# A four-layer graph network: the first layer's weight products taken at the nodes instead of at the sums, and the set-up made one block

## The chip, the cores and the metric

The kernel runs on one core of one Trainium2 chip. The metric is the device time of one launch in microseconds (us). The kernel before takes 3699.18 us, the median of 3 runs (3698.42 to 3700.94). Lower is better.

## The reference

There are 3125 nodes with 256 features, and 53,125 edges sorted by destination: 25,000 random edges both ways and one self-loop per node. Each of four layers has the form x = x + layer(relu(layernorm(x))). The first layer is the one that the change touches:

```
src = node_in[edge_src]                       # (E, 256): s0 = 64 scalars, s1 = 64 vectors of 3
a0, a1 = edge_attr[:, 0:1], edge_attr[:, 1:4]
out0 = alpha * ((s0*a0) @ w_00 + (1/sqrt 3) * einsum('eim,em,io->eo', s1, a1, w_11))
out1 = alpha * (einsum('ei,io,em->eom', s0, w_01, a1) + einsum('eim,io->eom', s1*a0, w_10))
msg_rad = silu(edge_len_emb @ fc_w1 / sqrt 10) * c @ fc_w2 / 8      # one number per edge
agg = segment_sum(concat(out0, out1) * msg_rad, edge_dst) / 4
```

The message is linear in the source row, with four coefficients per edge (a0 and the three of a1, each times msg_rad). So the 64 x 64 weights can be applied to the per-destination sums, to the source nodes, or to every edge. The second layer is an edge perceptron whose messages are averaged per node, with a 512-wide hidden layer, the third an eight-head attention, and the fourth a weighted sum with a two-layer perceptron.

## The kernel before

Nodes lie in 25 windows of 128. Edges are cut into 440 tiles of up to 128 edges, each tile within one destination window. Each engine has its own queue and program; semaphores order them, and a `Block` ends with all engines together. The order in each queue is written out by hand.

**Set-up, three blocks.** The first (L270 to L338) loads all inputs and weights: SP issues lengths, attributes, edge weights, sources, destinations, x; ScalarE's queue issues the small weights. It ends only when all have landed. The second (L405 to L572) counts edges per window on VectorE (L415, 24 counts), turns the counts into a plan (L424 to L453, with three small products on TensorE), and then runs the radial network in 9 blocks over 12 rounds, three steps deep: round `it` transposes lengths of block it (L513), multiplies block it-1 by fc_w1 (L522, six 512-column products into six PSUM banks, silu on ScalarE at L544), and block it-2 by fc_w2 (L531, 24 two-column products). Beside them run the layer norm of x (statistics L471, `combine` L347), and ScalarE's `rows0` (L549: two activations per window, four windows a round) that fills `tab0`, 256 columns per node. VectorE then lays the weights out (L485) and SP stores the edge records of 7 words. The third (L603 to L664) holds a path for unsorted edges, which is not entered, and clears the sums `acc0` with two memsets (L633, L663).

**First edge stage** (L739 to L811). Per tile n: SP loads the edge records; GpSimd gathers 128 source rows from `tab0` by an indirect DMA into a ring of eight (`gather_rows`, L684); VectorE makes the one-hot of local destinations (L776), and for even tiles its first scaled copy (L778); ScalarE makes the other scaled copies (L750); TensorE multiplies four scaled one-hots with the rows, 256 and three times 128 columns (L807, L810), and the plain one-hot with a column of ones for the degree (L811); VectorE adds the 641 sums to the window's place in `acc0` (L768), with the window number held in a register, eight of them loaded for every eight tiles (`window_values`, L691). Up to four tiles are between VectorE and TensorE.

**p0** (L819 to L862). Per window: ScalarE copies the sums (L824), TensorE transposes five blocks (L833), VectorE copies them (L853), TensorE multiplies by the 640 x 256 weight layout (L841), VectorE adds to x (L858) and takes the statistics for the next layer norm (L860).

**Later stages.** n1 (L890 on) is the second layer's node stage, which starts with `combine` (L909) while GpSimd clears `acc` (L882). The second edge stage (L1023 on) gathers 512-column rows. The third layer's attention stage gathers at L1328 and has VectorE operations with both inputs in SBUF. The last edge stage (L1710 to L1744) keeps its sums in four PSUM slots: `windows_in_slots` (L701) seeds each slot on ScalarE, waits until a window's last tile is done, and keeps it; TensorE (L1733) adds into the slot with start=False, and takes both the count to wait for and the slot from two register tables (`slots_of_tiles`, L696).

Of the kernel before, what the change touches and what calls it, by code (L numbers as in the profile page):

```python
# [25 lines left out]
P = 128  # L26
N, D = 3125, 256
E = 53125
# [15 lines left out]
REC = 7  # L44
SRC, DST, EWT, COEF = 0, 1, 2, 3
A0 = 5 * P
ACCW = A0 + 4
# [3 lines left out]
SLOPE = 0.2  # L51
C_RAD = float(np.float32(1.679177) / 8.0 / np.sqrt(2.0 * MUL) / 4.0)
# [98 lines left out]
def gnn_kernel(nc, x, src, dst, attr10, attr4, ew, w00, w11, w01, w10, fc1, fc2, W1, b1, W2, b2,  # L151
               gW, att_s, att_d, gbias, ggam, gbet, eps3, w1, b31, g1, be1, w2, b32, g2, be2, out):
    with ExitStack() as ctx:
# [8 lines left out]
        tab0 = nc.dram_tensor("tab0", (N, D), F32, kind="Internal").ap()  # L162
# [8 lines left out]
        acc0 = accf[:, 0:NW * ACCW].rearrange("p (w f) -> p w f", f=ACCW)  # L171
# [7 lines left out]
        h0 = edges[:, 0:NW * D].rearrange("p (w f) -> p w f", f=D)  # L179
        wp = sb("wp", [P, NT + 1])  # L180
        w128 = wp[:, 1:]
        plan = sb("plan", [P, NT + 32], I32)
        first = plan[0:1, 0:NT]
        win = plan[32:33, :]
        go = plan[64:65, 0:NT]
        slot = plan[96:97, 0:NT]
        ends = plan[64:65, NT:NT + NW]
        unsorted = sb("unsorted", [P, 1], I32)
        idx = sb("idx", [P, U], I32)
        co = sb("co", [P, U, 4])  # L190
        c0t = sb("c0t", [P, U])
        oh = sb("oh", [P, U, P])
        ohk = sb("ohk", [P, 2, 4, P])
        stage = sb("stage", [P, 2, ACCW])
        turned = sb("turned", [P, 2, A0])
# [10 lines left out]
        epsc = sb("epsc", [P, 1])  # L206
        wts = sb("wts", [P, 5 * D + 16])
# [56 lines left out]
        s_in = sem("a_inputs"); s_fc = sem("a_radial_weights"); s_set = sem("a_set"); s_w0 = sem("l0_weights")  # L264
# [4 lines left out]
        wB = wts[:, 0:5 * D].rearrange("p (t f) -> p t f", t=5)  # L269
        w0raw = stage[:, :, :]  # L270

        with nc.Block() as block:
            @block.sync
            def _(sp):

                sp.wait_ge(s_set, 5)
                sp.dma_start(a10[:, 0:EC * RB], attr10.rearrange("(p j) c -> p (j c)", p=ER)).then_inc(s_in, 16)
                sp.dma_start(a4, attr4.rearrange("(p j) c -> p (j c)", p=ER)).then_inc(s_in, 16)
                sp.dma_start(ewn, ew.rearrange("(p j) -> p j", p=ER)).then_inc(s_in, 16)
                sp.dma_start(srci, src.rearrange("(p j) -> p j", p=ER)).then_inc(s_in, 16)  # L280
                sp.dma_start(dsti, dst.rearrange("(p j) -> p j", p=ER)).then_inc(s_in, 16)
                sp.dma_start(nxti[0:ER - 1, :], dst[1:1 + (ER - 1) * EC].rearrange("(p j) -> p j", p=ER - 1)).then_inc(s_in, 16)
                sp.dma_start(nxti[ER - 1:ER, 0:EC - 1],
                             dst[1 + (ER - 1) * EC:E].rearrange("(p j) -> p j", p=1)).then_inc(s_in, 16)
                sp.dma_start(xs[:, 0:NW - 1, :], by_window(x)).then_inc(s_in, 16)
                sp.dma_start(xs[0:LAST, NW - 1, :], x[(NW - 1) * P:N, :]).then_inc(s_in, 16)
                sp.wait_ge(s_in, 9 * 16)

            @block.scalar
            def _(act):  # L290

                act.wait_ge(s_set, 5)
                for j in range(6):
                    act.dma_start(fw1[20 * j:20 * j + 10, j, 0:MUL], fc1).then_inc(s_fc, 16)
                    act.dma_start(fw1[20 * j + 10:20 * j + 20, j, MUL:P], fc1).then_inc(s_fc, 16)
                act.dma_start(fw2[0:MUL, 0:1], fc2).then_inc(s_fc, 16)
                act.dma_start(fw2[MUL:P, 1:2], fc2).then_inc(s_fc, 16)

                for h in range(2):
                    for k, w in enumerate((w00, w11, w01, w10)):  # L300
                        act.dma_start(w0raw[MUL * h:MUL * (h + 1), 0, MUL * k:MUL * (k + 1)], w).then_inc(s_w0, 16)
                act.wait_ge(s_fc, 14 * 16)
                act.wait_ge(s_w0, 8 * 16)

            @block.vector
            def _(dve):
                dve.memset(a10[:, EC * RB:], 0.0).then_inc(s_set, 1)
                dve.memset(fw1, 0.0).then_inc(s_set, 1)
                dve.memset(fw2, 0.0).then_inc(s_set, 1)
                dve.memset(xs[:, NW - 1, :], 0.0).then_inc(s_set, 1)  # L310
                dve.memset(nxti, N).then_inc(s_set, 1)
                dve.memset(ones[:, :], 1.0)
                dve.memset(c128, 128.0)
                dve.memset(wB, 0.0)
                dve.memset(zz, 0.0)
                dve.memset(epsc[:, :], EPS)
                dve.memset(padr, 0.0)
                dve.memset(wp[:, 0:1], -1.0)
                dve.memset(win[0:1, 0:NT + 2 * U], 0)
                dve.memset(recn, 0.0)  # L320
                dve.memset(blkT, 0.0)
                dve.memset(cnt[:, 0:1], 0.0)
                dve.memset(cnt[:, NW:NW + 1], float(EC)).then_inc(s_dve, 1)
                dve.wait_ge(s_dve, 1)
                dve.memset(padr[:, DST:DST + 1], FAR)
                dve.wait_ge(s_p, 4)
                dve.tensor_copy(iota_n[:, :], iota_i[:, :])
                dve.tensor_copy(tile_f, tile_i).then_inc(s_dve, 1)
                dve.wait_ge(s_dve, 2)
                dve.tensor_scalar(i128, tile_f, 128.0, None, ALU.mult)  # L330

            @block.gpsimd
            def _(pool):
                pool.iota(iota_i[:, :], [[1, P]], base=0, channel_multiplier=0).then_inc(s_p, 1)
                pool.iota(tile_i, [[1, NT]], base=0, channel_multiplier=0).then_inc(s_p, 1)
                pool.memset(ident[:, :], 0.0).then_inc(s_p, 1)
                pool.wait_ge(s_p, 3)
                pool.affine_select(out=ident[:, :], in_=ident[:, :], compare_op=ALU.not_equal, fill=1.0,  # L338
                                   base=0, pattern=[[-1, P]], channel_multiplier=1).then_inc(s_p, 1)
# [37 lines left out]
        s_clr = sem("cleared")  # L377
        s_tab = sem("table_stored")
        s_h0 = sem("l0_rows")
        s_wl = sem("l0_weights_laid")  # L380

# [5 lines left out]
        assert nB % 2 == 1 and (nB - 3) * 4 == NW - 1  # L387

        def has(it, lag):
            return not isinstance(it, int) or 0 <= it - lag < nB  # L390

        def over_blocks(eng, step, after={}):


            for it in range(3):
                step(it, it % 2)
                if it in after:
                    after[it]()
            with eng.Fori(1, nB // 2) as i:
                step(i * 2 + 1, 1)  # L400
                step(i * 2 + 2, 0)
            for it in range(nB, nB + 3):
                step(it, it % 2)

        with nc.Block() as block:  # L405
            @block.vector
            def _(dve):
                ch = Chain(dve, s_dve, at=2)
# [1531 lines left out]
```

## Time and profile before

| | |
|---|---|
| median of 3 runs | 3699.18 us |
| the profiled execution | 3710.09 us |
| its span, first to last instruction | 3708.2 us |
| TensorE busy, mean granted clock | 2967.0 us (80%), 0.828 |
| VectorE, ScalarE, GpSimd busy | 2540.2, 1689.6, 1710.5 us |
| DMA | 332.00 MB, mean 90 GB/s |

| stretch | from, to (us) |
|---|---|
| set-up | 0 to 241 |
| first edge stage | 241 to 884 |
| p0 | 884 to 957 |
| n1 | 957 to 1088 |
| last edge stage | 2983 to 3548 |

The trace gives each instruction with its start and duration, and for an idle engine what released it. "issue" means that the engine waited for nothing that the profile shows. A product in float32 leaves two records for the weight load and two for the product. Records of products are pipelined, so their durations overlap; the distance between starts is the rate.

### The profile page before, as it was taken

What the parts mean: (1) busy time and instruction counts of PE and PEld (TensorE: products, weight loads), DVE (VectorE), ACT (ScalarE), POOL (GpSimd) and SP (SyncE); (2) the same over time, 40 slices, a digit from 0 to 9 for tenths busy, and PEclk for the clock granted to TensorE, in tenths of its full rate; (3) what the DMA queues carried; (4) which work ended last, traced back from release to release, by engine and by line L of the source; (5) the groups of instructions that cost most, each with busy time, mean ns of one, the idle gap of its engine ahead of it and who ended that gap; (6) DMA issues with size and microseconds to landing.
All of it is one profiled execution on the core that took longest, in us unless ns stands there. A gap on an engine that the chain in (4) does not pass through costs nothing. (4 is left out here: it accounts for less than half of the span.)

```text
span 3708.2 us, 70131 instructions
## 1 busy us (share of the span) xinstructions
PE 2967.0 (80%) x13288; PEld 2143.4 (58%) x13344; DVE 2540.2 (69%) x6939; ACT 1689.6 (46%) x5249; POOL 1710.5 (46%) x1771
## 2 busy tenths in 40 slices
PE   1959999999789999999976899899999046555676
PEld 0759999998434444444465777677777034444434
DVE  4138888886558888888875888888888822222347
ACT  0437777775345555555524555665555210000015
POOL 0026666662115555555404454545542067777710
PEclk9769999999999999999987666766665576787788
DMA  2023333332225555555512222222222033333321
GB/s 78 23 59 96 96 96 96 92 92 43 83 90 150 154 150 150 153 152 150 136 47 88 68 67 68 69 69 69 67 67 43 16 118 102 104 103 105 104 34 35
DMA packets 194220, 332.00 MB, mean 90 GB/s; under 512 B 94171, under 2 KB 118978, under 8 KB 193908
## 3 DMA queue, kind: packets, MB, share of 16 engines
q0 software_dynamic: 98560, 290.27, 28.2%
q1 hardware_dynamic: 94558, 40.94, 4.1%
q14 instruction: 48, 0.39, 0.0%
q8 instruction: 14, 0.23, 0.0%
q10 hardware_dynamic: 1040, 0.16, 0.0%
HBM read 307.24 MB, written 23.99 MB: 89 GB/s over the span
## 5 line engine op out<-in xcount | busy, mean ns | idle before, releaser
L684 POOL DMA_INDIRECT edges<-tab,edges x1320 | 1248.5, 946 | 966.2 <-DVE stage L1050 206.1
L750 ACT ACTIVATE big<-oh,co 128x128 f32<-128x128 f32 x1540 | 490.4, 389 | 139.8 <-DVE oh L776 126.1
L1733 PE MATMUL ps<-edges,oh 128*128 128x256 f32 x880 | 327.4, 551 | 251.3 <-issue 250.4
L1733 PEld LDWEIGHTS ps<-edges,oh 128*128 128x128 f32 x880 | 249.0, 290 | 329.6 <-issue 274.5
L1719 DVE TENSOR_SCALAR oh<-iota_n,edges 128x128 f32<-128x128 f32 x440 | 165.1, 379 | 400.3 <-PE ps L1733 375.4
L810 PEld LDWEIGHTS ps<-edges,big 128*128 128x128 f32 x2640 | 365.1, 192 | 22.7
L768 DVE TENSOR_TENSOR acc<-acc,ps 128x641 f32 x440 | 361.5, 822 | 11.3 <-PE ps L811 8.3
L810 PE MATMUL ps<-edges,big 128*128 128x128 f32 x2640 | 366.5, 275 | 0.0
L807 PE MATMUL ps<-edges,big 128*128 128x256 f32 x880 | 301.2, 424 | 71.4 <-DMA edges<-tab,edges 37.6
L1055 DVE TENSOR_TENSOR acc<-acc,ps 128x512 f32 x440 | 298.2, 678 | 2.2 <-PE ps L1078 1.4
L1529 PEld LDWEIGHTS ps<-stage,big 128*128 128x128 f32 x880 | 216.7, 326 | 81.0 <-ACT stage L1370 55.6
L1743 ACT ACTIVATE acc<-ps 128x256 f32<-128x256 f32 x25 | 9.6, 383 | 543.1 <-PE ps L1733 543.1
L1091 PE MATMUL ps<-big,ohk 128*128 x825 | 251.3, 381 | 4.6 <-ACT ohk L1037 1.8
L1409 DVE TENSOR_TENSOR acc<-tmp,ps 128x264 f32 x440 | 188.0, 427 | 83.2 <-PE ps L1524 67.6
L1328 POOL DMA_INDIRECT edges<-tab,edges x152 | 151.9, 999 | 188.5 <-PE ps L1524 133.8
L1091 PEld LDWEIGHTS ps<-big,ohk 128*128 128x128 bf16 x880 | 85.3, 97 | 253.8 <-issue 249.5
L1078 PE MATMUL ps<-turned,oh 128*128 128x512 f32 x440 | 231.4, 608 | 0.0
L1078 PE MATMUL ps<-stage,oh 128*128 128x512 f32 x440 | 225.3, 594 | 1.2 <-DVE acc L1055 1.2
L1529 PE MATMUL ps<-stage,big 128*128 128x16 f32 x880 | 193.0, 350 | 36.5 <-ACT stage L1370 36.5
L1033 ACT ACTIVATE stage<-stage 128x512 f32<-128x512 f32 x220 | 138.6, 630 | 168.6 <-DVE stage L1050 168.6
L1328 POOL DMA_INDIRECT acc<-tab,edges x144 | 144.4, 1003 | 140.6 <-PE ps L1524 130.5
L776 DVE TENSOR_SCALAR oh<-iota_n,edges 128x128 f32<-128x128 f32 x440 | 131.2, 298 | 109.1 <-PE ps L811 106.0
(283 smaller groups left out, 6180.2 us busy)
## 6 DMA issues: line engine op xcount, KB each, us to landing
edges<-tab,edges POOLq DMA_INDIRECT x1472, 2.8
edges<-rec_d SPq DMA_DIRECT2D x440, 3.5 KB
tab<-edges SPq DMA_DIRECT2D x24, 256.0 KB, 2.0
tab<-big SPq DMA_DIRECT2D x24, 132.0 KB
xs<-in_x SPq DMA_DIRECT2D x1, 3072.0 KB
x_d<-xs SPq DMA_DIRECT2D x1, 3072.0 KB
tab<-big SPq DMA_DIRECT2D x3, 1024.0 KB
xs<-x_d SPq DMA_DIRECT2D x1, 2560.0 KB
```

Of the source, the lines that this page charges most:

```text
L684: pool.indirect_dma_start(ring[:, u, 0:width], None, table, bass.IndirectOffsetOnAxis(reci[:, n, SRC:SRC + 1], 0)).then_inc(s_g[u], 16)
L750: last = act.activation(ohc[:, u % 4, k, :], oh[:, u, :], ACT.Copy, scale=co[:, u, k:k + 1])
L768: dve.tensor_tensor(a, a, p, ALU.add).then_inc(s_acc, 1)
L807: mm(ps[:, b, 0:D], k[:, 0, :], h, start=True, stop=True)
L810: mm(o_, k[:, m, :], h4[:, 0:m + 1:m, :], start=True, stop=True)
L1055: dve.tensor_tensor(a, a, ps[:, 4 + u % 4, :], ALU.add).then_inc(s_acc, 1)
L1078: nc.tensor.matmul(ps[:, 4 + u % 4, :], oh[:, u, :], hidden_rows[u % 4], start=True, stop=True).then_inc(s_q, 1)
L1091: last = nc.tensor.matmul(ps[:, 2 + u % 2, :], oht1[:, u % 2, :], one(part[:, bass.ds(state["w"][u], 1), :]), start=(k == 0), stop=(k == 2))
L1328: pool.indirect_dma_start(ring2[b][:, u, :], None, tab2, bass.IndirectOffsetOnAxis(reci[:, n, SRC:SRC + 1], 0)).then_inc(s_g2[b], 16)
L1409: dve.tensor_tensor(a, tmp[:, :], ps[:, 6 + u % 2, 0:GQ], ALU.add).then_inc(s_acc, 1)
L1529: last = nc.tensor.matmul(ps[:, 4, 16 * u:16 * u + 16], oh2[b][:, u, :], fl[:, 16 * u:16 * u + 16], start=True, stop=True)
L1733: nc.tensor.matmul(one(ps[:, bass.ds(state["slot"][u], 1), 0:D]), oh[:, u, :], ring[:, u, 0:D], start=False, stop=True, skip_group_check=T ...
```

## The change

The first layer's weights are applied to the normed node rows, in the set-up: `tab0` now holds 512 columns per node, eight blocks of 64: the node's row times w_01, w_10 (three components), w_00, and w_11 / sqrt 3 (three components). The edge stage adds into four of these blocks per coefficient and so builds the 256 output columns directly, 256 + 3 x 128 product columns per tile as before. The sums lie in PSUM slots like those of the last edge stage, seeded with x, so that a kept slot is the new x. p0 goes, and with it `acc0` and its clearing.

The set-up is one block. Destinations are loaded first; counts, statistics and `combine` run before the rounds, the plan runs within rounds 0 and 1, and in each round three windows are normed, transposed, multiplied, kept, and stored. The radial products use three PSUM banks in place of six. Loops over rounds and tiles are written out in place of hardware loops. A record has 8 words (7 before).

In the first edge stage VectorE makes all four scaled one-hots in one operation, and plain ones in bf16 for four tiles at a time; ScalarE only seeds and keeps windows; TensorE loads window numbers and computes count and slot from them. The last edge stage uses the same functions. n1 takes its statistics itself.

```diff
-REC = 7
+REC = 8
+TW = 8 * MUL
 # set-up, TensorE
+                def turn(w):
+                    pe.wait_ge(s_h0, w + 1)
+                    wait_at_least(pe, s_k0, w - 1)
+                    for k in range(2):
+                        last = nc.tensor.transpose(ps[:, 4 + w % 2, P * k:P * (k + 1)], stage[:, w % 2, P * k:P * (k + 1)], ident[:, :])
+                    last.then_inc(s_t0, 1)
+                def products(w):
+                    if w == 0:
+                        pe.wait_ge(s_wl, 1)
+                    pe.wait_ge(s_k0, w + 1)
+                    wait_at_least(pe, s_u0, w)
+                    ha, hb = turned[:, w % 2, 0:P], turned[:, w % 2, P:D]
+                    mm(ps[:, 6, 0:3 * MUL], ha, wB[:, 0:3 * MUL], start=True, stop=True)
+                    mm(ps[:, 6, 7 * MUL:TW], ha, wB[:, 3 * MUL:4 * MUL], start=True, stop=True)
+                    mm(ps[:, 6, 3 * MUL:7 * MUL], hb, wB[:, 4 * MUL:TW], start=True, stop=True).then_inc(s_m0, 1)
+                def nodes(w):
+                    if w < NW:
+                        turn(w)
+                    if 0 < w <= NW:
+                        products(w - 1)
...
+                    for j in range(6):
+                        if has(it, 1):
...
+                            wait_at_least(pe, s_silu, m * 6 + j - HBANKS + 1)
+                            mm(ps[:, 1 + (m * 6 + j) % HBANKS, :], fw1[:, j, :], blkT[:, m % 2, :],
+                               start=True, stop=True).then_inc(s_h, 1)
+                        if j % 2:
+                            nodes(3 * it + j // 2)
 # set-up, ScalarE
+                def keep(w):
+                    act.wait_ge(s_m0, w + 1)
+                    wait_at_least(act, s_st0[w % 4], 16 * (w // 4))
+                    act.activation(ring[:, w % 4, :], ps[:, 6, :], ACT.Copy).then_inc(s_u0, 1)
+                for it in range(ROUNDS):
+                    for q in range(6):
+                        if has(it, 1):
...
+                            act.activation(hid[:, m % 2, 512 * q:512 * (q + 1)], ps[:, 1 + (m * 6 + q) % HBANKS, :], ACT.Silu,
+                                           scale=float(1.0 / np.sqrt(10.0))).then_inc(s_silu, 1)
+                        if q % 2:
+                            w = 3 * it + q // 2
+                            if w < NW:
+                                rows0(w)
+                            if 0 < w <= NW:
+                                keep(w - 1)
 # set-up, VectorE, before the rounds
+                dve.wait_ge(s_dst, 48)
...
+                for w in range(NW):
+                    if w == 0:
+                        dve.wait_ge(s_x0, 6 * 16)
+                    dve.bn_stats(st[:, w, :], xs[:, w, :]).then_inc(s_bn, 1)
+                combine(dve, 0, D)
 # the block for unsorted edges
-                dve.memset(accf[:, 0:CLEARED], 0.0).then_inc(s_clr, 1)
-                pool.memset(accf[:, CLEARED:NW * ACCW], 0.0).then_inc(s_clr, 1)
 # both edge stages in slots
+        def windows_of_tiles(n):
+            return nc.values_load_multi_w_load_instructions(win[0:1, bass.ds(n + U, U)], engines=PE_ONLY)[1]
+        def in_slot(pe, s_begun, w):
+            pe.wait_ge(s_begun, (w & 31) + 1)
+            return bass.ds(w & (SLOTS - 1), 1)
+        def zero_slots(s_zeroed):
+            for k in range(SLOTS):
+                nc.tensor.matmul(ps[:, k, :], zerob[:, 0:P], zerob[:, 0:1].to_broadcast([P, HID]),
+                                 start=True, stop=True).then_inc(s_zeroed, 1)
 # first edge stage, VectorE
+                def prepare(m):
+                    dve.wait_ge(s_rec, (m // U + 1) * (16 * U))
+                    dve.tensor_copy(reci[:, m:m + 4, SRC], rec[:, m:m + 4, SRC]).then_inc(s_idx, 1)
...
+                    dve.tensor_tensor(ohb[:, b:b + 4, :], iota_n[:, :].rearrange("p (a n) -> p a n", a=1).to_broadcast([P, 4, P]),
+                                      rec[:, m:m + 4, DST:DST + 1].to_broadcast([P, 4, P]), ALU.is_equal).then_inc(s_ohb, 1)
+                for n in range(NT):
+                    wait_at_least(dve, s_mm, n + 1 - KD)
+                    dve.scalar_tensor_tensor(ohc[:, n % KD, :, :], iota_n[:, :].rearrange("p (a n) -> p a n", a=1).to_broadcast([P, 4, P]),
+                                             rec[:, n, DST:DST + 1],
+                                             rec[:, n, COEF:COEF + 4].rearrange("p (c o) -> p c o", o=1).to_broadcast([P, 4, P]),
+                                             ALU.is_equal, ALU.mult).then_inc(s_oh, 1)
+                    if n % 4 == 1 and n + 3 < NT:
+                        prepare(n + 3)
 # first edge stage, TensorE
+                    bank = one(ps[:, in_slot(pe, s_begun, ws[u]), :])
+                    k, to, rows8 = ohc[:, n % KD], by_block(bank[:, 0:D], 4), by_block(ring[:, u, :], 8)
+                    mm(to, k[:, 0, :], rows8[:, 1:8:2, :], start=False, stop=True, skip_group_check=True)
+                    for m in range(3):
+                        mm(to[:, m:4:3 - m, :], k[:, 1 + m, :], rows8[:, 0:3 + 2 * m:2 + 2 * m, :],
+                           start=False, stop=True, skip_group_check=True)
+                    mm(bank[:, D:D + 1], ohb[:, n % BD, :], onesb[:, :], start=False, stop=True,
+                       skip_group_check=True).then_inc(s_mm, 1)
 # n1, VectorE
-                combine(dve, nm, D)
+                norm_stats(dve, nm, xs)
```

## Rows read from the trace of the kernel before

**Rows 1.** Busy time by stretch: us, PE, PEld, DVE, ACT, POOL, clock, DMA share, GB/s

```profile
300.00:880.00 580.00, 547.93 (x4051) 522.80 (x4050) 475.19 (x1313) 453.68 (x1521) 381.44 (x404) 1.00 0.38 94
...
1200.00:1400.00 200.00, 190.85 (x678) 84.47 (x692) 169.84 (x346) 102.79 (x231) 108.80 (x116) 1.00 0.52 151
```

**Rows 2.** Waits, 250 to 870 us: who waited for whom, total, times, longest

```profile
DVE oh L776 <- PE ps L811: 106.0, 53, 2.1
```

**Rows 3.** Timeline, first edge stage, one tile: start, us, engine, line, names, count

```profile
702.73 0.68 PE L807 MATMUL ps<-edges,big 128*128 128x256 f32 x2
...
703.24 0.83 PE L810 MATMUL ps<-edges,big 128*128 128x128 f32 x6
...
703.91 0.28 PE L811 MATMUL ps<-ones,oh 128*128 128x1 f32 x2
...
704.05 0.68 PE L807 MATMUL ps<-edges,big 128*128 128x256 f32 x2
```

**Rows 4.** Timeline, the ends of the first edge stage and the start of n1

```profile
241.34 58.26 SPq L735 DMA_DIRECT2D edges<-rec_d  x64
...
883.49 0.82 DVE L768 TENSOR_TENSOR acc<-acc,ps 128x641 f32 x1 [0.80 <-PE ps L811]
...
957.09 10.28 DVE L353 TENSOR_SCALAR mean<-mean 128x25 f32<-128x25 f32 x1
```

**Rows 5.** Line L691, loads of registers: duration ns min/median/max, first and last

```profile
L691 DVEq TENSOR_LOAD <-plan x112: 1846/1856/1879, 247.5 to 1853.3; - x112
L691 PEldq TENSOR_LOAD <-plan x55: 587/593/613, 1087.3 to 1839.1; - x55
```

**Rows 6.** Costliest groups of the page: count | busy us, mean ns | idle before, releaser

```profile
L684 POOL DMA_INDIRECT edges<-tab,edges x1320 | 1248.5, 946 | 966.2 <-DVE stage L1050 206.1
...
L1328 POOL DMA_INDIRECT edges<-tab,edges x152 | 151.9, 999 | 188.5 <-PE ps L1524 133.8
```

**Rows 7.** Timeline of the set-up

```profile
50.35 0.38 DVE L409 CAST acc<-big 125x425 f32<-125x425 int32 x1 [40.28 <-PEq L272]
...
68.96 0.06 DVE L422 MEMSET acc<- 125x1 f32 x1
...
80.86 0.41 DVE L458 COPY acc<-big 125x480 f32<-125x480 f32 x1
...
92.58 6.02 DVE L471 BATCH_NORM_STATS2 st<-xs  x13
...
101.35 0.18 DVE L362 TENSOR_SCALAR nbias<-nbias 128x25 f32<-128x25 f32 x1
...
214.38 0.21 DVE L466 TENSOR_SCALAR acc<-ps 125x48 f32<-125x48 f32 x1 [10.33 <-PE ps L531]
...
232.96 6.77 DVE L633 MEMSET acc<- 128x8050 f32 x1 [14.40 <-issue]
```

**Rows 8.** Timeline of one radial block

```profile
160.74 1.07 PE L513 MATMUL ps<-ident,acc 125*120 125x125 f32 x4
...
169.15 6.30 PE L531 MATMUL ps<-acc 128*125 128x2 f32 x48
169.35 0.60 ACT L544 ACTIVATE acc<-ps 128x512 f32<-128x512 f32 x1 [0.26 <-PE ps L522]
...
170.17 0.71 ACT L554 ACTIVATE edges<-xs,nbias,rstd  x1
...
175.31 1.07 PE L513 MATMUL ps<-ident,acc 125*120 125x125 f32 x4
```

**Rows 9.** Busy time by stretch, the attention stage's start

```profile
1995.00:2005.00 10.00, 7.53 (x35) 6.79 (x34) 4.50 (x17) 6.44 (x15) 7.56 (x9) 0.50 0.39 108
```

**Rows 10.** Line L1906: duration ns min/median/max

```profile
L1906 DVE SCALAR_TENSOR_TENSOR xs<-big,xs x5: 1491/1491/1493, 3682.5 to 3700.4; 128x1280 f32<-128x1280 f32 x5
```

**Rows 11.** Timeline, the last eight tiles of the last edge stage

```profile
3538.60 0.95 POOL L684 DMA_INDIRECT edges<-tab,edges  x1 [0.30 <-issue]
...
3540.69 5.70 PE L1733 MATMUL ps<-edges,oh 128*128 128x256 f32 x14 [6.22 <-issue]
```

More of the change, by code:

```diff
@@ L268, in gnn_kernel @@
         s_recw = sem("b_record_store"); s_recr = sem("b_records_ready")
[L269 to L339, printed above, removed]
@@ L375, in gnn_kernel @@
         hn = big[:, 0:NW * D].rearrange("p (w f) -> p w f", f=D)
[L377 to L380, printed above, removed]
         nB = EG // EB
-        assert nB % 2 == 1 and (nB - 3) * 4 == NW - 1
+        ROUNDS = nB + 3
+        HBANKS = 3
         def has(it, lag):
[L390 to L403, printed above, removed]
@@ L453, in _ @@
[L453 to L458 removed]
+                for w in range(NW):
+                    if w == 0:
+                        dve.wait_ge(s_x0, 6 * 16)
+                    dve.bn_stats(st[:, w, :], xs[:, w, :]).then_inc(s_bn, 1)
@@ L463, in step @@
+                    for part in beside.get(it, ()):
+                        part()
                     if has(it, 3):
@@ L488, in _ @@
-                put(0, 1, 0, 3, 1.0)
-                put(1, 0, 1, 3, 1.0)
-                put(1, 1, 2, 3, 1.0)
-                for m in range(3):
-                    put(2 + m, 0, m, 2, 1.0)
-                    last = put(2 + m, 1, None, 1, float(np.float32(1.0 / np.sqrt(3.0))))
-                last.then_inc(s_wl, 1)
-                dve.wait_ge(s_wl, 1)
+                dve.wait_ge(s_plan, 4)
             @block.tensor
             def _(pe):
-                pe.wait_ge(s_plan, 1)
-                nc.tensor.matmul(ps[:, 7, 64:64 + NW + 2], ones[0:ER, :], cnt, start=True, stop=True).then_inc(s_planp, 1)
@@ new lines, in nodes @@
+                def nodes(w):
[3 more added lines that the diff above has]
+                        products(w - 1)
+                pe.wait_ge(s_p, 4)
+                pe.wait_ge(s_plan, 1)
+                mm(ps[:, 7, 64:64 + NW + 2], ones[0:ER, :], cnt, start=True, stop=True).then_inc(s_planp, 1)
+                for it in range(ROUNDS):
+                    if it == 1:
+                        pe.wait_ge(s_plan, 2)
+                        mm(ps[:, 7, 64:64 + NT], dlb[0:NW, :], Mt[0:NW, :], start=True, stop=True).then_inc(s_planp, 1)
@@ new lines, in _ @@
+            @block.tensor
+            def _(pe):
+                mm = nc.tensor.matmul
+                zero_slots(s_zeroed)
+                for n in range(NT):
+                    u = n % U
+                    if u == 0:
+                        ws = windows_of_tiles(n)
+                    pe.wait_ge(s_oh, n + 1)
+                    if n % 4 == 0:
+                        pe.wait_ge(s_ohb, n // 4 + 1)
+                    pe.wait_ge(s_g[u], g0 + 16 + n // U * 16)
+                    bank = one(ps[:, in_slot(pe, s_begun, ws[u]), :])
[6 more added lines that the diff above has]
+                       skip_group_check=True).then_inc(s_mm, 1)
```

444 lines of the change are left out of this document (208 added, 236 removed).

## The prediction

> **What bounds the kernel now.** I read the busy time by stage first [rows 1]. In the first edge stage (L739 to L811, 440 tiles) TensorE is busy 548 us of 580 at the full clock (granted 1.00). Its grid says which wait ends last: VectorE's one-hot waits for TensorE's last product 106 us in all, so the two run in a ring, with TensorE as its slowest member [rows 2]. One tile on TensorE takes 1.325 us, from L807 at 702.73 to the next at 704.05 [rows 3]: 0.51 for the 256-column product, 0.67 for three of 128 columns (0.223 each), 0.14 for the 1-column degree product. The stage runs from the first record load at 241.34 to the end of the last addition at 884.3 [rows 4], so 643 us, 1.46 per tile. The excess over 1.325 comes in steps of eight tiles: VectorE loads eight window numbers into registers in 1.86 us [rows 5], and TensorE then waits. Behind it stands GpSimd: a gather costs 0.95 us and 0.30 of issue, 1.25 per tile [rows 6, 11]. Ahead of the stage lies the set-up, in order of time [rows 7]: VectorE has nothing to do until the last input lands at 50.35, counts, lets the radial blocks begin at 80.86, and the last block ends at 214.38. A block takes 14.57 us (160.74 to 175.31), TensorE without a gap: 8.4 for transposes and six 512-column products, 6.2 for 24 two-column ones [rows 8].
>
> **The change, part by part** (bounds in brackets).
>
> *Set-up starts earlier.* Destinations are now the first three DMAs, and the counts wait for them alone. I take 7.5 us for their landing (VectorE's own memsets end at about 10 now, fewer precede; between 4 and 25, since nothing shows when these three landed). The counts took 50.35 to 68.96, less two copies of 0.4 that move: 17.8, to 25.3. Now 25 statistics follow at 0.46 each (13 in 6.02 [rows 7]): 36.9. Combining took from 98.6 to 101.5 [rows 7]: 39.8. Weights and iota casts, some 1.6: 41.4 against 80.86 now, **-39.5** (-20 to -43). The plan's waits, 12 us ahead of the blocks before, are now inside them (next item).
>
> *The node products enter the blocks.* 25 windows, three a round. Each adds on TensorE two 128-column transposes and 192 + 64 + 256 columns: by [rows 3] 0.3 + 1.0 at the full clock, 2.6 at half. It also adds a stall. The order on ScalarE is silu q=1, then both halves of `rows0(w)`, and on TensorE product j=1, then `turn(w)`, which waits for that `rows0`. Silu starts at 169.35 when its product is done, `rows0` ends at 170.17 + 0.71, so 1.53 later [rows 8]; with 0.2 of pipeline ahead and 0.1 of semaphore the stall is 1.85. Behind the waiting transpose stand the products of j=2 and 3 and so ScalarE's next silu: nothing runs beside it. A round at the full clock is then 14.6 + 3 x 3.15 = 24; wholly at half it is 1.3 + 10.2 + 10.2 + 3 x 4.45 = 35. TensorE at 75% busy in the second attention stage's start ran at a granted 0.50, its lower level 1.2 GHz [rows 9], so gaps do cost clock; the blocks of before mix both levels. I take 27: 12.4 more in 8.33 rounds is 103, plan waits (two products in round 1, each behind a vector chain) 8, less about 1.5 for round 0, which has no radial work: **+109.5** (+83 to +177).
>
> *Tail of set-up.* 214.38 to 241.34 holds the record store and two memsets of 6.8 in parallel [rows 4, 7]. The memsets go, the store grows by 8/7 (about 1.7): **-5** (-7 to -2). The 25 table stores (256 KB) leave SP during the blocks, one per 5 to 9 us, hidden by TensorE.
>
> *First edge stage.* TensorE per tile: the same 256 + 3 x 128 columns, the degree product now bf16: 1.14. ScalarE's scalings (1540) and VectorE's 641-column additions go; VectorE gets one 4 x 128 operation. Its nearest row is 1.49 us for 1280 elements [rows 10], so about 0.7, plus a quarter of a like one for the bf16 one-hots and of two 0.2 us ones: 0.95, hidden by the gather. Eight window numbers cost TensorE one load of 0.59 [rows 5] in place of 1.86 on VectorE: 1.14 + 0.07 = 1.21, under GpSimd's 1.25. So the gather binds: 440 x 1.25 + 13 (6.6 until the first gather, 6 behind the last) = 563. Against it: in the attention stage, where VectorE's long operations have two SBUF inputs, a gather takes 999 ns in the mean against 946 elsewhere [rows 6]. Here such operations are 0.7 long instead of 0.42 and fill a like share or more: expected waiting goes with the square of the length, 0.05 to 0.15 per tile. I take 0.10: 1.35 x 440 + 13 = 607, **-36** (563 to 721: -80 to +78; the far end is the first rival).
> The Trainium skill (SBUF — State Buffer, section "SBUF: two separate sides") says that VectorE with two SBUF inputs, against a GpSimd operation that reads SBUF, takes the shared port for its whole instruction and the other blocks. By that the new operation, 0.7 us in each 1.25, would put off a gather by up to its whole length, to 1.95 a tile; the trace agrees in direction, with 53 ns in the mean [rows 6].
> Rows are now 2 KB, 256 KB in 1.35 us or 194 GB/s. The second edge stage moves such rows too, at 151 GB/s and a DMA share of 0.52 [rows 1]; scaled, 0.67, so the landing hides within the ring of eight. Record loads already run ahead of their use.
>
> *The stage after it (p0, L819 to L862) goes.* From 884.3 to 956.6, half a microsecond ahead of L353 [rows 4]: **-72**. Its cover does not matter: nothing else ran.
>
> *Next node stage.* 25 statistics (11.6 us) now stand ahead of its combining. But the tensor_scalar at L353 there took 10.28 us [rows 4], held until 967.4 by GpSimd's clearing of `acc`, which starts with the stage. The statistics fill that hole: **+1.6** (0 if they also run beside it; +12 if the memset holds them up as well).
>
> *Last edge stage.* TensorE idles 6.2 us while it loads 16 numbers, with checks, ahead of its last eight tiles, and starts them only when the last gather is 2.1 us old [rows 11]. With one unchecked load, the last eight products are no longer held by the loads (some 6 us), and the hitch of the same kind at each earlier eight goes (some 5 us: the gathers took 3538.6 - 2983.8 = 554.8 for 439 steps, 6 over 1.25 each): **-11** (-13 to 0).
>
> Sum: -39.5 + 109.5 - 5 - 36 - 72 + 1.6 - 11 = **-52.4**. The profiled execution took 3710.1 (span 3708.2), so 3657.7; it was 0.3% slower than the median of the runs, 3699.2, from which the same difference gives **3647**.
>
> **Rivals.**
> 1. *TensorE's instruction queue binds the first edge stage (slower).* 18 array records a tile, some eight register operations for slots and addresses, four waits. The two-column products go at 6.30 us for 48 loads and 48 products, at most 0.065 per record [rows 8]. 18 x 0.065 + 8 x 0.055 = 1.61 a tile, 721 us, +78 in place of -36: 3761. It decides from 1.47 a tile on. Against: if a product's records leave the queue as one, it is near 1.0. Chance 0.12.
> The Trainium skill (TensorE: Matmul & The Clock Gate, section "Step-by-step: what each phase is for") gives about 62 ns per matmul where the sequencer's own code decodes it; 18 of these would be an estimated 1.12 us before the register work, the same side.
> 2. *The shared port costs a gather half the operation (0.35).* 1.60 a tile, 717: 3757. For it, two inputs in SBUF; against, 53 ns in the trace. Chance 0.08.
> 3. *The set-up stays at half clock.* Round 35: +67 more, 3714. For it [rows 9]; against, the blocks of before recover within each round. Chance 0.15.
> 4. *Both hidden terms are kind:* round 24, gather 1.25: -27 - 44 = 3576. Chance 0.25.
> 5. *No gain from wider rows* (landing grows until tiles take 1.46 as now): 3647 + 36 = 3683. Against: share 0.67. Chance 0.05.
>
> **How the numbers follow.** Forecast 0.35 (own range 3605 to 3690). The 80% range must reach rival 4 and, above, rival 3 and part of 1 and 2: **3575 to 3735**. A measurement tells 0.2%, 7.4 us. Slower: rivals 1 and 2 whole (0.20), most of 3 (3714 is 15 above; with its spread 0.09 of its 0.15 is slower): with the forecast's own tail taken into account, 0.27. Same 0.06. Faster 0.67.
>
> **What would show it.** Right: first block near 41, rounds of about 27 with idle before the node transposes ended by ScalarE's `rows0`; gathers 1.35 apart with TensorE under 95% busy in the first edge stage and gather records longer than 946 ns; node stage starting straight after it; last edge stage 11 us shorter. Wrong: TensorE idle there ended by "issue" (rival 1), gather records of 1.3 us (2), a granted clock of 0.5 over the set-up (3), gathers at 1.25 throughout (4).

## The result, and the profile after

The changed kernel takes 3716.07 us in the median of 7 runs (3706.95 to 3717.68); the kernel before takes 3699.18 (3696.64 to 3703.14). The ratio is 1.0039, 95% interval 1.0027 to 1.0051: slower by 0.4%, where 1.4% faster was forecast. The profiled execution has a span of 3705.2 us, 3.0 less than that of before, since this execution was the quickest of its kernel's seven (3706.95) and that of before (3710.09) slower than all seven of its own. What follows is worked out between these two executions; the difference to the medians is taken up again under what stays open.

The head of the changed kernel's page (engines, slices, then DMA queues with packets, MB and share of 16 engines):

```profile
span 3705.2 us, 64497 instructions
PE 3067.9 (83%) x12679; PEld 2030.9 (55%) x12737; DVE 2398.8 (65%) x6245; ACT 1219.7 (33%) x3748; POOL 1746.2 (47%) x1770
...
PEclk9777999999999999999986665666666556565678
...
q8 instruction: 61, 1.00, 0.1%
q14 instruction: 134, 1.10, 0.1%
```

ScalarE lost its scalings (1689.6 us busy before, 1219.7 now). The last two rows are queues that bring the engines their own code while they run: q8 in packets of 16,384 bytes, q14 in packets of 8192. In the kernel before, they carried 14 and 48 packets. 44 of the 61 fall between 300 and 900 us, in the first edge stage, whose TensorE code is written out tile by tile now. The 134 of q14 lead to the loss.

The stages of the changed kernel, in order of time (timeline rows: start, us, engine, line; VectorE, SyncE, GpSimd, ScalarE and GpSimd again):

```profile
40.07 0.40 DVE L459 COPY acc<-big 125x480 f32<-125x480 f32 x1
...
298.21 1.06 SPq L766 DMA_DIRECT2D edges<-rec_d  x2
...
305.21 1.48 POOL L700 DMA_INDIRECT edges<-tab,edges  x1 [303.04 <-DVE edges L778]
...
901.56 0.95 POOL L700 DMA_INDIRECT edges<-tab,edges  x1 [0.30 <-issue]
...
911.06 0.18 ACT L830 ACTIVATE deg<-ps 128x1 f32<-128x1 f32 x1
...
1043.78 0.95 POOL L700 DMA_INDIRECT edges<-tab,edges  x1 [121.50 <-SPq L992]
...
1928.05 1.22 POOL L1296 DMA_INDIRECT edges<-tab,edges  x1 [43.14 <-SPq L1286]
...
2837.28 0.94 POOL L1296 DMA_INDIRECT edges<-tab,edges  x1 [2.62 <-PE ps L1492]
...
3533.08 0.95 POOL L700 DMA_INDIRECT edges<-tab,edges  x1 [0.30 <-issue]
```

Against [rows 4, 7, 11] and the same gathers in the trace of before (first of the second edge stage 1087.88, first and last of the attention stage 1975.69 and 2836.91, first of the last edge stage 2983.75 and here 2981.88):

| stretch | before, us | after, us | difference | forecast |
|---|---|---|---|---|
| start to the first radial block | 80.9 | 40.1 | -40.8 | -39.5 |
| blocks, and tail to the first record load | 160.5 | 258.1 | +97.7 | +104.5 |
| first edge stage | 643.0 | 613.0 | -30.0 | -36 |
| to the first gather of the second edge stage | 203.6 | 132.5 | -71.0 | -70.4 |
| second edge stage and the stage after it | 887.8 | 884.3 | -3.5 | 0 |
| attention stage, first to last gather | 861.2 | 909.2 | **+48.0** | none |
| to the first gather of the last edge stage | 146.8 | 144.6 | -2.2 | 0 |
| last edge stage, to its last product | 564.0 | 561.5 | -2.5 | -11 |
| rest | 160.5 | 161.8 | +1.3 | 0 |

All rows but one came within 9 us of their forecast, and these together make -51.0 for a forecast -52.4. That the sum is nearer than its rows is luck: misses of +8.5, -6.8, +6.0 and -3.5 cancel. The one row is a stage that the change does not touch.

What VectorE does there. Waits of VectorE in the attention stage, 1980 to 2850 us (line waited for, total, times, longest), first of the kernel before, then of the changed one:

```profile
DVE acc L1409 <- PE ps L1524: 65.1, 112, 2.4
...
DVE tmp L1396 <- issue: 10.8, 22, 0.6
```

```profile
DVE acc L1377 <- PE ps L1492: 62.2, 117, 1.0
DVE tmp L1364 <- issue: 50.7, 17, 3.5
```

The same line, the same operation: 17 waits with a mean of 3 us for nothing that the profile shows, where there had been short ones. The stage's loop is turned 17 times (three groups of eight tiles a turn), so it jumps back 16 times, and 16 of the 17 waits stand right behind such a jump: 3.08 to 3.48 us each, where the kernel before has 0.59 to 0.64. These waits grew by 39.9 us in all; the stage grew by 48.0. The timeline of one such place in the changed kernel, with the wait in brackets:

```profile
2176.74 0.42 DVE L1371 TENSOR_TENSOR acc<-acc 128x256 f32<-128x256 f32 x1
2180.36 0.42 DVE L1364 TENSOR_TENSOR tmp<-acc,rr 128x256 f32<-128x256 f32 x1 [3.21 <-issue]
```

and in the kernel before:

```profile
2166.40 0.42 DVE L1403 TENSOR_TENSOR acc<-acc 128x256 f32<-128x256 f32 x1
2167.42 0.42 DVE L1396 TENSOR_TENSOR tmp<-acc,rr 128x256 f32<-128x256 f32 x1 [0.59 <-issue]
```

In the changed kernel's trace the branch back to the loop's start stands just ahead of these two rows, at 2176.52; between the rows VectorE has no record of any kind, registers included, for 2.2 us. The queue q14, 1900 to 2900 us, before and after:

```profile
q14 instruction: 14, 0.11, 0.0%
```

```profile
q14 instruction: 94, 0.77, 0.2%
```

These are 80 packets of 8 KB more, five for each of the 16 jumps, which lie 50.8 us apart. In the turn that begins with this branch they start 1.0, 3.5, 6.4, 26.4 and 45.2 us behind it.

### The profile page after: what moved, and what is told of

It is laid out like the page before. It is cut to its first block and busy times, and to the rows that moved or that the text cites. A ratio compares the mean times of both kernels' runs of the same rounds, so it can differ in the third digit from the quotient of the medians.

```text
span 3705.2 us, 64497 instructions
## 1 busy us (share of the span) xinstructions
PE 3067.9 (83%) x12679; PEld 2030.9 (55%) x12737; DVE 2398.8 (65%) x6245; ACT 1219.7 (33%) x3748; POOL 1746.2 (47%) x1770
## 5 line engine op out<-in xcount | busy, mean ns | idle before, releaser
L700 POOL DMA_INDIRECT edges<-tab,edges x1320 | 1296.7, 982 | 1172.8 <-DVE edges L778 304.4
L1701 PE MATMUL ps<-edges,oh 128*128 128x256 f32 x880 | 466.3, 651 | 94.0 <-issue 35.1
L790 DVE SCALAR_TENSOR_TENSOR big<-iota_n,edges 128x512 f32<-128x512 f32 x440 | 330.0, 751 | 172.0 <-PE ps L815 167.0
L1687 DVE TENSOR_SCALAR oh<-iota_n,edges 128x128 f32<-128x128 f32 x440 | 162.8, 372 | 400.0 <-PE ps L1701 386.7
L1701 PEld LDWEIGHTS ps<-edges,oh 128*128 128x128 f32 x880 | 210.2, 289 | 350.2 <-issue 345.6
L811 PE MATMUL ps<-edges,big 128*128 128x256 f32 x880 | 302.9, 426 | 55.9 <-DVE big L790 25.6
L1296 POOL DMA_INDIRECT edges<-tab,edges x152 | 151.7, 998 | 188.6 <-PE ps L1492 133.9
L1364 DVE TENSOR_TENSOR tmp<-acc,rr 128x256 f32<-128x256 f32 x440 | 184.0, 418 | 55.0 <-issue 51.5
L1296 POOL DMA_INDIRECT big<-tab,edges x144 | 142.5, 990 | 140.7 <-PE ps L1492 133.1
L827 ACT ACTIVATE xs<-ps 128x192 f32<-128x192 f32 x25 | 8.3, 330 | 584.8 <-PE ps L815 562.7
```

The source lines that it names most:

```text
L700: pool.indirect_dma_start(ring[:, u, 0:width], None, table, bass.IndirectOffsetOnAxis(reci[:, n, SRC:SRC + 1], 0)).then_inc(s_g[u], 16)
L790: dve.scalar_tensor_tensor(ohc[:, n % KD, :, :], iota_n[:, :].rearrange("p (a n) -> p a n", a=1).to_broadcast([P, 4, P]), rec[:, n, DST:DS ...
L811: mm(to, k[:, 0, :], rows8[:, 1:8:2, :], start=False, stop=True, skip_group_check=True)
L1296: pool.indirect_dma_start(ring2[b][:, u, :], None, tab2, bass.IndirectOffsetOnAxis(reci[:, n, SRC:SRC + 1], 0)).then_inc(s_g2[b], 16)
L1364: dve.tensor_tensor(tmp[:, 0:D].rearrange("p (h c) -> p h c", c=CH), a[:, 0:D].rearrange("p (h c) -> p h c", c=CH), r8.to_broadcast([P, HE ...
L1701: nc.tensor.matmul(one(ps[:, at, 0:D]), oh[:, u, :], ring[:, u, 0:D], start=False, stop=True, skip_group_check=True).then_inc(s_q, 1)
```

## The experiments

Theory A: the change moved the place of VectorE's attention loop in its instruction stream. The loop has 321 VectorE instructions; in the built programs it begins after 840 of VectorE's instructions in the kernel before (72 modulo 128) and after 1572 in the changed one (36 modulo 128), because the first edge stage's VectorE code is written out now. A packet of 8 KB, called a piece from here on, holds 128 instructions: in the last edge stage GpSimd's code is two instructions per gather, written out, and q14 brings a packet each 80.2 us, 64 gathers of 1.25. By theory A the loop stays loaded at the one place and not at the other. Theory B: the stage is slower for another reason, TensorE's clock or a buffer that lies elsewhere.

**e1.** 72 waits ahead of the loop, whose condition holds already, so that they stop nothing; each two of them become one instruction, 36 in all.

```
                 dve.wait_ge(s_set, 4)
+                for _ in range(72):
+                    dve.wait_ge(s_set, 4)
```

> The changed kernel with 36 more instructions on VectorE, all waits that are already met, ahead of the second attention stage's loop; nothing else differs. Theory A (place of VectorE's code): in the changed kernel the loop of 321 VectorE instructions begins at another place in the instruction stream than before, touches one 8 KB piece of code more than stays loaded, and is fetched anew at each of its 17 turns, each jump back costing about 3 us. 36 more instructions put the loop where it stood in the kernel before, modulo 128 instructions of 64 bytes: fetches in the stage fall from 88 to about 12, the 3 us gaps at the jump go, the 440 gathers of that stage take 861 us in place of 909, and the time falls by 45 to 50 us to about 3668. Theory B (the stage is slower because of the granted clock, or because a buffer that it uses lies elsewhere): no change, 3716 within 4, fetches stay at 88.

Measured: 3659.63 us (3654.4 to 3664.55), ratio to before 0.987 (0.9845 to 0.9894). Gathers of the stage from first to last 862.4 us. Code and waits, 1900 to 2900 and 1980 to 2850 us:

```profile
q14 instruction: 14, 0.11, 0.0%
```

```profile
DVE acc L1377 <- PE ps L1494: 66.3, 120, 1.0
DVE tmp L1364 <- issue: 10.8, 22, 0.7
```

The 50.7 us of waits are the 10.8 of before again. 36 instructions that do nothing made the kernel 43.7 us faster, from a span of 3705.2 to 3661.5. They move no buffer, so theory B falls. The ratio of 0.987 is also what the change is worth with the loop in its old place; the forecast, 3647 of 3699, was 0.986.

**e2.** The same, with 184 waits, in the kernel before.

> The kernel before with 92 more met waits on VectorE ahead of the second attention stage's loop, which puts that loop at the place modulo 128 where the changed kernel has it. Theory A: the stage starts to fetch its code at each turn, some 80 to 90 fetches, gaps of about 3 us at the jump back, its gathers take 909 us in place of 861, and the time rises by 45 to 50 us to about 3747. Theory B: only the waits' own 2 us, 3699 to 3702.

Measured: 3749.26 us (3745.0 to 3756.85), ratio 1.0117 (1.0091 to 1.0142). Gathers 902.0 us in place of 861.2, 94 packets. Waits of VectorE:

```profile
DVE acc L1409 <- PE ps L1526: 60.3, 107, 2.4
DVE tmp L1396 <- issue: 52.8, 19, 3.4
```

So the loss also comes in a kernel that has nothing of the change.

**e6.** The control: 256 waits in the changed kernel, 128 instructions, a whole piece.

> Control for the place of the code: the changed kernel with 128 more met waits on VectorE ahead of the loop, so that the loop stands one whole 8 KB piece later, at the same place within a piece. By theory A nothing changes: some 94 fetches from 1900 to 2900 us, gathers of the second attention stage in 909 us, 3716 us plus at most the waits' own 3 us. If the gain of the 36 waits came from the waits themselves, their time or what they let go ahead (rival B2), this kernel is as fast, near 3660.

Measured: 3714.92 us (3709.52 to 3720.84), ratio 1.0031 (1.002 to 1.0042); gathers 916.1 us, 95 packets. What counts is the place modulo 128, not the waits.

**e7 and e8.** 172 and 212 waits in the changed kernel, 86 and 106 instructions.

> The changed kernel with 86 more met waits on VectorE ahead of the loop. The fetches of the changed kernel come when VectorE has done some 32, 160 and 288 of the loop's 321 instructions, so pieces begin there and the loop begins about 96 instructions into a piece. From that, with 86 more, it begins at about 54, ends before its fourth piece (54 + 321 = 375 of 384), and stays loaded: some 14 fetches, gathers of the stage in 862 us, a time near 3660. If only the exact place of the kernel before is good (rival), it is 909 us and 3716.

> As the one before with 106 in place of 86 waits: the loop begins at about 74 of a piece, reaches 11 instructions into a fourth piece (74 + 321 = 395), and by theory A is fetched anew at each turn: some 90 fetches, gathers in 902 to 912 us, a time near 3716. If up to four pieces of the loop stay loaded and something else made the changed kernel fetch, 862 us and near 3660.

Measured: gathers in 911.3 and 907.5 us, 94 packets each (3699.42 and 3698.43 us in one execution each, so the stage's length is what tells). e8 came as expected, e7 did not: I had read the start of a piece off the times of the fetches, as if a fetch came when VectorE enters a piece. With the seven counts below, it comes some 7 to 30 instructions later, so my piece boundaries were that much off.

**e9 and e10.** 56 and 120 waits, 28 and 60 instructions, to see whether the rest of the theory holds with the boundary moved.

> The changed kernel with 28 more met waits on VectorE ahead of the loop. The loop stayed loaded at 36 more and was fetched anew at 0, 86, 106 and 128 more. Theory A, its start of a piece corrected: 321 instructions lie in three pieces of 128 from 64 places out of 128 and in four from the other 64; the places that stayed loaded must then be one stretch of 64 that holds 36 and neither 0 nor 86, so it begins between 1 and 22 and ends between 64 and 85. 28 lies in it for any of these: some 14 fetches from 1900 to 2900 us, gathers of the second attention stage in 855 to 865 us, 3645 to 3665 us. If only the place of the kernel before is good: 905 to 915 us and near 3700.

> As the one before with 60 more waits, near the other end of the stretch that theory A allows (it ends between 64 and 85): 14 fetches, gathers in 855 to 865 us, 3645 to 3665 us. If the good places are a narrow stretch around 36: some 94 fetches, 905 to 915 us, near 3700.

Measured: 863.4 and 851.1 us, with 14 and 15 packets; 3666.51 and 3649.71 us in one execution each. With 28, 36 and 60 added instructions the loop stays loaded, with 0, 86, 106 and 128 it does not. All seven counts (six places modulo 128) agree with one stretch of 64 places out of 128, those from which 321 instructions lie in three pieces and not four. My reading of the five fetches: a loop of three pieces and the piece that is loaded ahead behind it make four, which fit; with a fourth piece and the one behind it there are five, and each is fetched anew in every turn.
The Trainium skill (Advanced Engine Details and Errata, section "Sequencer and Instruction Queues", under "ISA Cache") gives an engine other than TensorE 32 KB for its instructions: four pieces of 8 KB, which agrees with the seven counts. It gives lines of 16 KB and only two of them; the packets of q14 here are 8192 bytes, and 16384 only on q8, so of the line's size the trace decides otherwise for VectorE.

**e3.** The set-up's stall. Theory C: it is ScalarE's order alone. ScalarE makes the rows of window w + 1 in the slot of window w:

```
+                rows0(0)
                 for it in range(ROUNDS):
...
                             w = 3 * it + q // 2
-                            if w < NW:
-                                rows0(w)
                             if 0 < w <= NW:
                                 keep(w - 1)
+                            if w + 1 < NW:
+                                rows0(w + 1)
```

> The changed kernel with ScalarE making the rows of node window w+1 in the slot of window w, behind the keeping of the products of w-1, so that they are done a slot before TensorE's transposes wait for them. Theory C (the stall of 1.6 us per window is ScalarE's order alone): 23 stalls of 1.62 us go, the rounds of the set-up fall from 26 to about 21.5 us, the first gather comes near 268 in place of 305, and the time falls by some 37 us to about 3679. Rival D (TensorE then waits elsewhere, for VectorE's copy of the turned rows or for the hidden buffers, or the clock falls): the first gather stays above 290 and the time falls by less than 15 us. The second attention stage keeps its 909 us, since VectorE's code does not move.

Measured: 3657.56 us (3652.65 to 3663.24), ratio 0.9863 (0.9841 to 0.9885). The first gather comes at 249.50 in place of 305.21, 55.7 earlier where 37 were expected. TensorE in the changed kernel, one slot between two of the waits:

```profile
163.55 0.44 PE L490 MATMUL ps<-ident,stage 128*128 128x128 f32 x2 [1.62 <-ACT stage L572]
163.83 0.49 PE L499 MATMUL ps<-wts,turned 128*128 128x192 f32 x2
164.16 0.33 PE L500 MATMUL ps<-wts,turned 128*128 128x64 f32 x2
164.33 0.65 PE L501 MATMUL ps<-wts,turned 128*128 128x256 f32 x2
164.81 1.88 PE L532 MATMUL ps<-acc 120*128 120x512 f32 x4
168.31 0.44 PE L490 MATMUL ps<-ident,stage 128*128 128x128 f32 x2 [1.62 <-ACT stage L572]
```

and in e3:

```profile
153.03 0.44 PE L490 MATMUL ps<-ident,stage 128*128 128x128 f32 x2
...
156.07 0.44 PE L490 MATMUL ps<-ident,stage 128*128 128x128 f32 x2
```

From one transpose to the next, a slot takes 3.04 us in place of 4.76: 1.72 less, 5.2 in a round of three. But rounds fell by 6.8 us, from 25.6 (the mean of four, 122.86 to 225.2) to 18.8 (the same four). The rest is in the two-column products, whose duration follows the clock (min/median/max in ns, changed kernel and e3):

```profile
L547 PE MATMUL ps<-acc x432: 167/348/371, 95.1 to 278.1; 128*125 128x2 f32 x144
```

```profile
L547 PE MATMUL ps<-acc x432: 167/248/370, 79.9 to 222.4; 128*125 128x2 f32 x144
```

The mean granted clock over 100 to 230 us is 0.75 and 0.73, no better in e3, but it is a mean over time, idle stretches too. By their durations, more of the two-column products ran at the lower of the two levels (0.50, 1.2 GHz) with the stalls: the 48 records of a round took 8.8 to 9.7 us, and 6.7 to 7.5 in e3. Rival D falls. Of the 55.7 us, 43.7 are left between the spans (3705.2 and 3661.5): in this execution the first edge stage's gathers took 604.8 us in place of 596.3, and the attention stage's 913.4 in place of 909.2. No run shows why.

**e4.** The first edge stage: does VectorE's second SBUF input hold up GpSimd? The iota goes to an unused PSUM bank, the operation reads it there:

```
+                iota_p = ps[:, 7, 0:P]
+                dve.tensor_copy(iota_p, iota_n[:, :]).then_inc(s_ip, 1)
+                dve.wait_ge(s_ip, 1)
...
-                    dve.scalar_tensor_tensor(ohc[:, n % KD, :, :], iota_n[:, :].rearrange(...
+                    dve.scalar_tensor_tensor(ohc[:, n % KD, :, :], iota_p.rearrange(...
```

> The changed kernel with the iota row that VectorE's 512-column operation of the first edge stage reads copied into a PSUM bank first, so that this operation reads one large tensor from SBUF-side data and one from PSUM in place of two from SBUF. Theory E (two SBUF inputs on VectorE hold up GpSimd's gathers): gather records of that stage fall from 1051 ns in the mean to under 970, the step from 1.358 us to about 1.26 to 1.29, the stage from 596 to 555 to 570 us, the time by 25 to 40 us. Rival F (the long records come from the DMA queue or from 2 KB rows): records stay at 1051 ns and the time within 5 us of 3716, or it is slower if the operation itself gets longer.

Measured: 3680.24 us (3671.24 to 3683.72), ratio 0.9932 (0.9911 to 0.9953); gathers from first to last 559.3 us in place of 596.3, a step of 1.274 in place of 1.358. Groups of the first edge stage, changed kernel and then e4 (busy us, mean ns):

```profile
L700 POOL DMA_INDIRECT edges<-tab,edges x440 | 462.5, 1051 | 437.8 <-DVE edges L778 304.4 <-issue 119.1 <-PE ps L815 13.4
...
L790 DVE SCALAR_TENSOR_TENSOR big<-iota_n,edges 128x512 f32<-128x512 f32 x440 | 330.0, 751 | 172.0 <-PE ps L815 167.0 <-issue 1.4
```

```profile
L700 POOL DMA_INDIRECT edges<-tab,edges x440 | 424.8, 966 | 437.4 <-DVE edges L779 303.0 <-issue 116.2 <-PE ps L820 18.1
...
L795 DVE SCALAR_TENSOR_TENSOR big<-ps,edges 128x512 f32<-128x512 f32 x440 | 329.0, 749 | 138.7 <-PE ps L820 133.3
```

The operation is as long as it was (749 ns against 751), the gathers' own records fall from 1051 to 966 ns with the same 2 KB rows. So of the 105 ns over the 946 of [rows 6], 85 came from where the iota lay; rival F falls. The 20 ns that remain stand beside the operation that makes the plain one-hots (693 ns, once in four tiles), which still has both inputs in SBUF; that they belong together was not tested. TensorE is busy 512.4 us of the 530 from 320 to 850 in e4, so faster gathers would gain little more.
The Trainium skill's rule on the shared port (SBUF — State Buffer, section "SBUF: two separate sides") agrees in direction: two SBUF inputs hold a GpSimd operation up, one does not. That the hold is the whole instruction would allow up to 0.75 us a gather; the mean here was 0.105.

**e5.** e3 and e4 together, with 70 waits (35 instructions, since e4 adds one) ahead of the attention loop.

> The three edits of the first runs in one kernel: rows of the set-up made a slot ahead on ScalarE, the iota row of the first edge stage in PSUM, and met waits on VectorE that put the second attention stage's loop at the place of the kernel before. If the three gains add: first gather near 250, first edge stage 560 to 570 us, second attention stage 862 us, and a time of 3716 less 58, 36 and 56 = 3566, between 3555 and 3580. If they share a resource (TensorE's clock, or TensorE as the bound of the first edge stage), 3590 or more.

Measured: 3561.04 us (3558.75 to 3565.33), ratio to before 0.9618 (0.9602 to 0.9634): 3.8% faster than the kernel before, with the change's own design kept. The page's first line, and its gathers in the first edge stage:

```profile
span 3560.6 us, 64533 instructions
```

```profile
L701 POOL DMA_INDIRECT edges<-tab,edges x440 | 429.3, 976 | 381.1 <-DVE edges L780 246.6 <-issue 116.8 <-PE ps L821 17.6
```

First gather 248.5, first edge stage 563.1, attention stage 853.9 us, first to last gather, where e3, e4 and e1 had 249.5, 559.3 and 862.4: stage by stage the three gains add. So do the ratios: 1.0039 less the gains of e1, e3 and e4 gives 0.959, and 0.9618 is no further off than their intervals allow.

## Why the prediction was wrong

**Set-up starts earlier: right** (-40.8 for -39.5). The destinations landed at 9.55, 2 us later than taken, and the rest of the counts made up for it.

**Node products in the blocks: right in place and kind, close in size.** Blocks and tail came 6.8 us under the forecast. The round took 25.6 us for 27, the wait stood where it was said (TensorE's transposes for ScalarE's rows), 1.62 us idle for 1.85. The shares inside the 27 were off: e3's round of 18.8 is the 14.6 of [rows 8] with 3 x 1.3 added and a little; so the stalls and what they did to the clock were 6.8 together, where 5.6 for the stalls and 3 for the clock had been taken. Rival 3, the lower level throughout, did not happen: the granted clock was 0.75 from 100 to 230 us, where the blocks before the change had 0.76 (82 to 214).

**First edge stage: right.** 613.0 us for 607; the step was 1.358 for 1.35, and the term behind it, 0.10 us of waiting for VectorE in each gather, was 0.105, of which e4 shows 0.085 to come from VectorE's second input in SBUF. Rival 1 (TensorE's queue) and rival 2 (half the operation) did not happen: TensorE's weight loads waited 56.6 us for issue in 570, and the gather's median record stayed at 947 ns. Nor did rival 5, since the ring stayed ahead: GpSimd waited 12.5 us for TensorE in the same 570. One sum in it is wrong: [rows 3] give 0.51 + 0.67 = 1.18 us for TensorE's large products of a tile, not 1.14 with the degree product included. A tile took 1.21 us in the changed kernel (703.80 to 705.01) before any load of window numbers, so TensorE was nearly as slow as the gathers' 1.25; since the gathers took 1.358, that cost little here. (In rival 4, three microseconds less in 8.33 rounds are 25 us, not 27.)

**The stage after it, and the statistics: right** (-71.0 for -70.4, the two terms read together).

**Last edge stage: the size was wrong.** -2.5 for -11. The hitches at every eight tiles gave 3.7 of their 5. The other term, that "the last eight products are no longer held by the loads (some 6 us)", gave nothing. The last product of the kernel before, and then TensorE's last tiles in the changed kernel:

```profile
3547.02 0.69 PE L1733 MATMUL ps<-edges,oh 128*128 128x256 f32 x2 [0.64 <-issue]
```

```profile
3537.44 1.22 PE L1701 MATMUL ps<-edges,oh 128*128 128x256 f32 x2 [0.86 <-DMA edges<-tab,edges]
3539.23 1.22 PE L1701 MATMUL ps<-edges,oh 128*128 128x256 f32 x2 [0.58 <-DMA edges<-tab,edges]
3540.74 1.22 PE L1701 MATMUL ps<-edges,oh 128*128 128x256 f32 x2 [0.29 <-issue]
3542.18 1.21 PE L1701 MATMUL ps<-edges,oh 128*128 128x256 f32 x2 [0.23 <-issue]
```

TensorE waits for gathers to land. The last product comes 9.1 us behind the issue of the last gather (3533.08), where it had been 8.4 before (3538.60, [rows 11]). By the traces' semaphore events the last gather had landed at 3546.83 before and at 3541.66 now, 0.2 and 0.5 us ahead of that product. The loads of window numbers that I removed stood beside that landing; I read the 6.2 us of idle as a cost because its releaser was "issue", and did not ask when the last rows land. A tile also takes 1.22 us now, at the lower clock, where seven tiles took 5.70 us behind the loads [rows 11]. TensorE's granted clock over 3000 to 3530 us fell from 0.73 to 0.60, with its work spread evenly; it cost nothing there, since the gathers stayed 1.25 us apart. This reading rests on the two traces; no run was made for it.

**The step that failed** is the sum itself: it has no term for the stages that the diff leaves alone, and the prediction put none into its range. Forecast and rivals all priced what the engines do, and none what loading their code does. Writing out the first edge stage's VectorE code moved each VectorE instruction behind it. One loop behind it is near the size that stays loaded, and it lost its place: +48.0 us in the profiled executions, which is -51 turned into -3. e1, e2 and e6 show that the place of this loop's code is the cause. The range of 3575 to 3735 held the result only because it was made wide for other rivals, none of which happened.

**What stays open.** Between the profiled executions the change is worth -3.0 us, between the medians +16.9. Of these 20 us, 11 are the profile of before (3710.09 for a median of 3699.18) and 9 that of after (3706.95 for 3716.07). Executions do differ by so much: the kernel before took 3695.8 to 3714.61 beside e1, and the first edge stage's gathers took 591.2 to 600.6 us in seven kernels that are alike up to its end (the changed one, e1, e6 to e10). So the loss of a stage is better known than that of the whole kernel: taking the fetches away was worth 43.7 us between the spans, and 0.0169 of 3699, 62 us, between the ratios, with an interval of about 10 us either way. What made up that difference no run shows. Nor does one show where the 8 us of the 48 lie that the waits behind the jumps do not hold, or why the attention stage took 851 to 854 us in e10 and e5 and 862 to 863 in e1 and e9.

## What to carry to other kernels

Code is a resource of each engine: when an edit writes out a loop, or adds instructions ahead of one, look at the instruction queues of the page and at the waits for "issue" at the head of every loop behind it, in stages that were not touched too. If a loop of VectorE's that is near the size of this one (321 instructions) suddenly waits some 3 us at each turn, move its start, by instructions that do nothing if need be, before judging the edit. And where an idle time has no releaser, ask what would be late next before booking it as a gain: here a landing stood behind it.

## What was not expected of the hardware

- VectorE's code came in packets of 8192 bytes, 128 instructions. A loop of 321 stayed loaded from three of the six places tried, all within one stretch of 64 out of 128. From the other three it cost five packets and over 3 us of idle VectorE at each of 16 jumps back: 41 to 48 us of a kernel (e2 against the kernel before, and the changed kernel against it).
- Behind the jump back to a loaded loop VectorE was idle for 0.6 us (a register load of 0.60 included), behind one that was not loaded for 3.1 to 3.5, and for 3.6 to 4.2 in e7.
- VectorE's operation of 512 columns read its iota from PSUM as fast as from SBUF (749 against 751 ns), and by that alone freed GpSimd's gathers of 85 ns each.
- Removing 1.62 us of idle TensorE saved more than its length, 2.3 us a window, since the two-column products of the round then ran at the lower clock less often, by their durations; the mean granted clock showed nothing of it.
